# Extra small-tile products on TensorE and four extra copies on SyncE after the last step

## What was changed

After the last step, TensorE runs `small_tiles`: products whose weights fill only some columns (32 or 17) or some rows (16, 50, 64 or 113) of the array, with full ones (`wide`) between the groups. They write to banks that nobody reads afterwards. SyncE makes four copies of 16 rows of `qk_lo`, each row three times, into 48 rows of `raw[0]`, and waits for each. They are 96 KB each.

```diff
@@ -1651,6 +1651,7 @@
         s_veps = sem("var_eps2_ready")
         s_rstd = sem("rstd2_ready")
         s_norm = sem("out_ready")
+        s_rows = sem("rows_copied")
         s_store = [sem(f"out_stored{i}") for i in range(4)]
 
         block = ctx.enter_context(nc.Block())
@@ -1745,6 +1746,10 @@
                     sp.dma_start(tile_rows(out, g - 2), y[:, (g - 2) % 4]).then_inc(s_store[(g - 2) % 4], 16)
             for i in range(4):
                 sp.wait_ge(s_store[i], 16 * STEPS2 // 4)
+            for n, rows in enumerate((slice(0, 16), slice(0, P, 8), slice(0, 16), slice(0, P, 8))):
+                src = qk_lo[(B - 1) % 2][rows, 0, 0, 0:512].unsqueeze(1).to_broadcast([16, 3, 512]).bitcast(F32)
+                sp.dma_start(raw[0][0:48, n % 2, 0:2, :].rearrange("p t c -> p (t c)"), src).then_inc(s_rows, 16)
+                sp.wait_ge(s_rows, 16 * (n + 1))
 
         @block.gpsimd
         def _(pool):
@@ -1895,6 +1900,76 @@
                                 val_hi[b % 2][:, t, :], val_lo[b % 2][:, t, :], t == 0, t == QT - 1)
                 ins.then_inc(s_av, 1)
 
+            def small_tiles():
+
+                weights = probs[:, 0, :]
+                ident_b = ident[:].bitcast(BF16)
+                q, k = qk_hi[(B - 1) % 2][:, 0, 0, :], qk_hi[(B - 1) % 2][:, 1, 0, :]
+                banks = [p_pair[0][:, 0:512], p_pair[0][:, 512:S], p_pair[1][:, 0:512], p_pair[1][:, 512:S]]
+
+                def wide():
+                    nc.tensor.matmul(p_one[1][:, 0:256], ident_b[:, 0:P], ident_b[:, 0:256], start=True, stop=True)
+
+                def columns(i, j, m):
+                    o = banks[0][32 * j:32 * j + m, 65 * i:65 * i + 65]
+                    nc.tensor.matmul(o, weights[:, 32 * i:32 * i + m], weights[:, P:P + 65], start=True, stop=True)
+
+                def rows(r, n, bank):
+                    at = slice(64 * r, 64 * r + 50)
+                    nc.tensor.matmul(banks[bank][:, 0:n], q[at, 0:P], k[at, 0:n], start=True, stop=True)
+
+                for _ in range(4):
+                    wide()
+                for i in range(4):
+                    for j in range(4):
+                        columns(i, j, 32)
+                for _ in range(4):
+                    wide()
+                for i in range(4):
+                    for j in range(4):
+                        columns(i, j, 17)
+                for i in range(4):
+                    wide()
+                    for j in range(4):
+                        columns(i, j, 32)
+                for _ in range(4):
+                    wide()
+                for n in range(12):
+                    rows(n % 2, 512, n % 2)
+                for _ in range(4):
+                    wide()
+                for n in range(8):
+                    rows(0, 512, 0)
+                for _ in range(4):
+                    wide()
+                for n in range(24):
+                    rows(n % 2, 64, n % 2)
+                for _ in range(4):
+                    wide()
+                for n in range(12):
+                    rows(0, 64, 0)
+                for _ in range(4):
+                    wide()
+                for n in range(8):
+                    at = slice(64 * (n % 2), 64 * (n % 2) + 64)
+                    nc.tensor.matmul(banks[n % 2], ident_b[at, 0:P],
+                                     ident_b[at, 0:256].unsqueeze(1).to_broadcast([64, 2, 256]),
+                                     start=True, stop=True)
+                for _ in range(4):
+                    wide()
+                for n in range(8):
+                    at = slice(32 * (n % 4), 32 * (n % 4) + 16)
+                    nc.tensor.matmul(banks[n % 4], weights[at, 0:P], weights[at, 0:512], start=True, stop=True)
+                for _ in range(4):
+                    wide()
+                for n in range(6):
+                    nc.tensor.transpose(banks[0][:, 0:113], weights[0:113, 0:P], ident[0:113, 0:113])
+                for _ in range(4):
+                    wide()
+                for n in range(16):
+                    nc.tensor.matmul(banks[0][:, 0:96], q[:, 0:P], k[:, 0:96], start=True, stop=True)
+                wide()
+
             for g in range(STEPS2 + 2):
                 if g < STEPS2:
                     scores(g)
@@ -1906,6 +1981,8 @@
                     weighted_values(g - 2)
                 for r in next_jobs(g)[1:]:
                     qk_transposes(g // QT + 1, r)
+
+            small_tiles()
 
         @block.scalar
         def _(act):
```

## The program it belongs to

```python
def _L0_ffn_ref(x, ...):
    q = _fff(x, q_node_w, q_node_b, q_w1, q_b1, q_w2, q_b2)
    k = _fff(x, k_node_w, k_node_b, k_w1, k_b1, k_w2, k_b2)
    v = _fff(x, v_node_w, v_node_b, v_w1, v_b1, v_w2, v_b2)
    scale = 1.0 / np.sqrt(LATENT).astype(np.float32)
    attn = jax.nn.softmax(jnp.einsum('bqd,bkd->bqk', q, k) * scale, axis=-1)
    return jnp.einsum('bqk,bkd->bqd', attn, v)
# x is (8, 1024, 256), float32
x = _layernorm(x + _L0_attn_ref(x, Wq, Wk, Wv, Wo), axis=-1)
x = _layernorm(x + _L0_ffn_ref(x, ...), axis=-1)
```

## Where the time went without the edit

| | before |
|---|---|
| time, median of 3 executions | 2171.34 us (2157.69 to 2174.64) |
| span of the profiled execution | 2154.8 us |
| mean granted TensorE clock | 0.962 |
| TensorE busy | 1932.9 us, 90% |
| VectorE busy | 1598.2 us, 74% |
| ScalarE busy | 1349.5 us, 63% |
| GpSimd busy | 947.3 us, 44% |
| HBM traffic over the span | 102 GB/s |

### One profiled run, no edit

The page is one execution under the profiler, slowest core; times in us unless marked ns, Lnnn a source line. Parts: engine busy times, 40 slices in busy tenths (PEclk is TensorE's granted clock), DMA queues, the critical chain, the costliest instruction groups (busy, mean ns, idle before and its releaser), DMA issues. The chain is left out here.

```text
span 2154.8 us, 44841 instructions
## 1 busy us (share of the span) xinstructions
PE 1932.9 (90%) x14352; PEld 1540.0 (71%) x14352; DVE 1598.2 (74%) x4188; ACT 1349.5 (63%) x2511; POOL 947.3 (44%) x1472
## 2 busy tenths in 40 slices
PE   3899999999999999999999972887889599999997
PEld 2567667767677676676676661776878589999997
DVE  2687787986987977977978843696988367777775
ACT  2688787886877777787777722575766244444442
POOL 4333442564565456556546665100030755555511
PEclk8999999999999999999999965999999799999999
DMA  6675757767766867767576463979787333333311
GB/s 207 102 127 80 161 100 135 115 134 149 118 137 171 133 104 171 136 95 174 125 123 134 100 180 118 294 237 296 252 273 225 105 90 95 94 96 96 94 40 37
DMA packets 207299, 304.55 MB, mean 141 GB/s; under 512 B 48430, under 2 KB 108891, under 8 KB 207067
## 3 DMA queue, kind: packets, MB, share of 16 engines
q1 hardware_dynamic: 157322, 195.73, 44.5%
q0 software_dynamic: 29440, 68.98, 11.0%
q10 hardware_dynamic: 20304, 36.97, 4.7%
HBM read 104.16 MB, written 115.87 MB: 102 GB/s over the span
## 5 line engine op out<-in xcount | busy, mean ns | idle before, releaser
L1453 DVE CUSTOM_DVE_ANT_0 above<-p_half,above 128x512 f32<-128x512 f32 x1024 | 683.9, 682 | 184.4 <-ACT above L1155 133.4
L1155 ACT ACTIVATE above<-p_diff 128x512 f32<-128x512 f32 x1024 | 604.1, 606 | 206.6 <-PE p_diff L1036 174.9
L1036 PE MATMUL p_diff<-d_stack,q_stack 96*128 96x512 bf16 x1024 | 392.2, 386 | 19.0 <-DMA d_stack<-d_parts 14.0
L1040 PE MATMUL p_half<-k_stack,q_stack 96*128 96x512 bf16 x1024 | 386.7, 380 | 13.8 <-DVE row_max L1453 11.8
L1760 POOL DMA_INDIRECT raw<-sorted_y,slot x192 | 202.5, 1055 | 349.0 <-DMA sorted_y<-y_tile 293.9
L1085 PEld LDWEIGHTS p_pv<-v_win,w_win 128*128 128x128 f32 x2048 | 299.4, 195 | 45.4 <-ACT w_win L1180 6.3
L1085 PE MATMUL p_pv<-v_win,w_win 128*128 128x34 f32 x2048 | 287.4, 265 | 2.2 <-ACT w_win L1180 2.1
L207 POOL DMA_INDIRECT sorted_x<-y,slot x192 | 199.5, 1039 | 92.0 <-issue 50.0
L2007 ACT ACTIVATE pt_hi<-p_one 128x512 fp32r<-128x512 f32 x128 | 69.5, 595 | 247.6 <-PE p_one L1883 247.6
L1036 PEld LDWEIGHTS p_diff<-d_stack,q_stack 96*128 96x128 bf16 x1024 | 138.7, 136 | 72.5 <-issue 31.5
L1174 ACT ACTIVATE w_win<-p_win 128x512 f32<-128x512 f32 x256 | 154.5, 604 | 48.9 <-PE p_win L1061 43.6
(11 more groups left out here) (277 smaller groups left out, 4977.0 us busy)
## 6 DMA issues: line engine op xcount, KB each, us to landing
sorted_x<-zeros SPq DMA_DIRECT2D x141, 256.0 KB, 3.4
x_tile<-sorted_x SPq DMA_DIRECT2D x141, 256.0 KB, 4.1
sorted_y<-y_tile ACTq DMA_DIRECT2D x141, 256.0 KB, 3.6
q_stack<-q_parts SPq DMA_DIRECT2D x256, 96.0 KB, 3.1
k_stack<-k_parts SPq DMA_DIRECT2D x256, 96.0 KB, 3.8
d_stack<-d_parts SPq DMA_DIRECT2D x256, 48.0 KB, 3.9
v_win<-v_tiles POOLq DMA_DIRECT2D x16, 544.0 KB, 5.1
v_win<-v_tiles POOLq DMA_DIRECT2D x32, 272.0 KB, 6.2
```

Of the source, the lines that this page charges most:

```text
L1036: nc.tensor.matmul(p_diff[s % 2][:], qs, d_stack[0:SPLIT_ROWS, h, :], start=True, stop=True).then_inc(s_diff, 1)
L1040: nc.tensor.matmul(p_half[s % 3][:], qs, k_stack[0:SPLIT_ROWS, h, HALO + S // 2:HALO + S], start=True, stop=True).then_inc(s_half, 1)
L1155: nc.scalar.activation(above[:, s % 4], p_diff[s % 2][:], ACT.Relu).then_inc(s_above, 1)
L1453: nc.vector.tensor_tensor_reduce(out=above[:, s % 4], in0=p_half[s % 3][:], in1=above[:, s % 4], scale=1.0, scalar=-3.0e38, op0=ALU.add, o ...
```

## Measured

The edit cost 0.52% of the run time.

The kernel after the change took 2176.39 us as a median of 17 executions (2164.57 to 2187.31). The kernel before, in 17 executions beside it, took 2164.37 us (2157.69 to 2177.32). The ratio is 1.0052, with a 95% interval of 1.0034 to 1.0070. On 2164 us that is 11.3 us more, with bounds of 7.4 and 15.1 us.

What follows compares the result with a forecast made beforehand. The longer of two added branches, TensorE's 26 us of products over SyncE's 13 us of copies, sets the end, 6.3 us behind it unchanged. Growth of 20 us, or 13 with overlap, taken as 17 on 2171: 2188 us, range 2172 to 2206.

Steps and rivals of the forecast that it cites:

- its base: Starting time of the kernel before, 2171 us, to which the predicted 17 us were added.
- The step that failed: At the kernel's end: one chain ending in SyncE's last store, with 6.3 us behind the longer added branch unchanged.
- The 17: Predicted growth at the end, 17 us, taken between about 20 without tile overlap and about 13 with it.
- The mis-sized term: TensorE's added products after the last step: 26 us from 2143.7 us, to about 2169 us, if tiles do not overlap.
- The 48 on column tiles: Added TensorE products on column tiles: 48 at 0.1 us, 5 us.
- The 20 of 512 columns on 50 rows: Added TensorE products: 20 of 512 columns, 4.6 us.
- The eight of 512 columns in float32: Added TensorE products: eight of 512 columns in float32 at 0.43 us, 3.4 us.
- the overlap of tiles: In TensorE's added products: if those on different tiles overlap, the end moves by about 13 us, not about 20.
- The 45 full ones: Added TensorE products: 45 of 256 columns at 0.11 us, 5 us.
- The rest: Other TensorE products: 36 of 64 columns 3.6 us; eight bf16 1.8; six transposes and sixteen of 96 columns 2.5.
- The copies: SyncE's branch from 2148.5 us: four 96 KB copies in turn, 3.1 us each, about 13 us, to 2161 us.
- The rival that did not come: Small tiles halve TensorE's clock or cost double: products 50 us, time 2216 us; chance of over 1% slower 0.34.

## Review

### Why the prediction was right and where it was wrong

**The main cause.** The change costs 11 us because TensorE's 21.8 us of added products outlast what ended the kernel before, a closing DRAIN of 9.2 us on GpSimd, by 10.8 us; the copies cost nothing beside them. Counted from the last real product's start, GpSimd arrives at 11.1 us and TensorE, after the change, at 21.9. With the products alone the tail was the same 22.2 us; with only the first quarter of them, over 6 us, it stayed at 11.4, as before; with the copies alone it was 15.4.

**The direction and the range.** The forecast was 2188 us, some 17 us over the first median of before, with the likeliest case within 1% (0.63). The measured 2176.39 us lies in the range of 2172 to 2206, though the step under it failed, and the change of 0.52% is a real one, clear of noise (1.0034 to 1.0070). The size was forecast half as large again as it is. The forecast lies 12 us above the measured time; some 7 us of that are its base, a first median of 3 executions (2171.34 us) over the 2164.37 of 17.

**The step that failed.** The prediction took a single chain for the end, TensorE, VectorE and GpSimd, then SyncE's last store, and kept "the 6.3 us behind it unchanged": it took SyncE's wait at the closing barrier for a fixed cost that follows whichever branch ends last. The 6.3 us were only the distance between SyncE's arrival and GpSimd's, 6.1 us, and the 0.2 us in which all engines then close. GpSimd's DRAIN starts beside its own last operation (2145.4 us before) and takes 9177 to 9181 ns in every run, so it is a third branch, beside the other two. With the copies alone, SyncE arrived last and the end came 0.3 us later. With the reciprocal root of the last tile on GpSimd left out of the kernel before, the DRAIN started 3.8 us earlier relative to the last real product and the kernel's tail shrank by 3.7 us, although SyncE arrived only 0.8 us earlier. The row read "SyncE waited for TensorE's sequencer, 6.3 us", while TensorE's last product had ended 4.8 us before that wait began: the engine named in such a row need not be the one that was late.

**What the step does to the sum.** The prediction took the end to move by 2169 - 2148.5, about 20 us, without overlap. With the right rule the same 26 us of products give 2169.7 + 0.3 - 2154.8, about 15 us. The measured 21.8 us of products give about 11 with the right rule, and 10.8 was measured; with the kept 6.3 us they would give 2165.5 - 2148.5, 17 us, which is just what was forecast. So the barrier accounts for the whole excess of about 6 us in the difference. The 17 was the middle between two sums, and that it matches the measured length of the products is luck.

**The mis-sized term.** The products were put at 26 us if tiles do not overlap; they took 21.8. The 48 on column tiles were put at 5 us and took 2.2 (0.59 and 0.58 us for two groups of 16, and four times 0.25 for the last 16). The 20 of 512 columns on 50 rows were put at 4.6 us and took 3.6: twelve that alternate between two row tiles cost 0.13 us each, eight on one tile 0.26. The eight of 512 columns in float32 were put at 3.4 us, 0.43 each, and took 2.2. That price is the one of a record: a float32 product shows as two, 0.23 us each at 272 columns. By rows the eight would cost 6.9 us as full ones (an estimate from these 0.23 us), and on four row tiles in turn they took 2.2, part of it at the lower clock: a price too low and an overlap left out cancel in part. The prediction named the overlap of tiles as its lower case, rightly.

TensorEngine Tiling (Array Packing) in the Trainium skill, section Theoretical Speedup, gives up to 2 times for a contraction of at most 64 rows. This case's trace agrees: 0.26 over 0.13 us, and the same for 64 columns, where 24 alternating products took as long as 12 on one tile, 1.46 us. The alternating ones also write to two banks in turn. That alone doesn't make them fast: in the kernel before, two products of 512 columns on 96 rows into different banks take 0.22 us each (starts at 1004.67, 1004.89 and 1005.11 us). The 45 full ones were put at 5 us and took about 6.7: 0.13 us each in a row of four at full clock, 0.24 at half clock, and 0.21 for a single one between groups of column tiles. The rest was sized well.

**The copies.** They were put at 3.1 us each and 13 us together, and took 2.6 and 10.3. Their branch was the shorter one, as forecast, and it ended 6.5 us before TensorE's.

**The rival that did not come.** The prediction's way to over 1% slower was a clock halved by the small tiles, or small tiles that cost twice what full ones do, 50 us in all; they took 21.8. The clock was halved for a small part only. The windows of the changed kernel (us, length, then busy time and count of PE, PEld, DVE, ACT and POOL, granted clock, DMA share, GB/s):

```profile
2167.00:2169.00 2.00, 2.00 (x30) 1.72 (x29) 0.00 (x0) 0.00 (x0) 0.00 (x0) 1.00 0.06 17
2169.00:2171.40 2.40, 2.40 (x22) 1.90 (x22) 0.00 (x0) 0.00 (x0) 0.00 (x0) 0.98 0.31 41
2171.40:2174.20 2.80, 2.80 (x17) 0.88 (x16) 0.00 (x0) 0.00 (x0) 0.00 (x0) 0.50 0.14 35
2174.20:2177.00 2.80, 2.80 (x24) 1.49 (x24) 0.00 (x0) 0.00 (x0) 0.00 (x0) 0.91 0.00 0
```

The granted clock falls to 0.50, 1.2 of 2.4 GHz, at about 2171.3 us, and is back at 1 at about 2174.8. TensorE was busy without a gap before it fell, with 36 products of 64 columns on 50 rows and two groups of four full ones. The price can be read from one group: four full products took 0.96 us at the low level and 0.54 at the high one. Over the 3.4 us at the low level that is at most 1.7 us of the 21.8, an estimate from half the clock. Which of the products ahead of the fall brought it about was not tried.

### What to carry to other kernels

The end of this kernel is a race of arrivals, one for each engine, and in all six traces it came 0.2 to 0.3 us behind the latest of them. So add each closing DRAIN's start and duration, and price an added tail only by what it exceeds the latest. SyncE's wait at the closing barrier was the distance to the slowest arrival (6.3 us before, 0.2 with the copies alone), not a fixed cost, and the engine that its row names may not be the late one. Where GpSimd arrives last, ending its last work earlier shortens the tail (-3.7 us here), and work on other engines under its DRAIN is free (6.2 us of products cost 0.0).

### What was not expected of the hardware

- GpSimd's closing DRAIN takes 9177 to 9181 ns in all six traces, also when its last work ends 3.8 us earlier; SyncE's takes 7 ns, VectorE's 446 to 521 and ScalarE's 677 to 681. At the end of the first part of the kernel before, GpSimd's takes 13.3 us, from 1316.5 to 1329.8 us, with GpSimd's last five operations under it; they end at 1322.9. TensorE had arrived there at 1313.8 us, and the second part starts on all engines at 1330.0, so GpSimd ends that part too. What the DRAIN does in the time behind the last operation (8.6 us at the end, 6.9 here) was not tried. VectorE: DVE Perf Modes in the Trainium skill, section The DRAIN you can't avoid, puts the DRAINs of the runtime's own preamble and postamble at about 12 ns on all five engines. The closing DRAINs here stand on a line of the kernel; SyncE's 7 ns is of that size, and the measured 9.2 us of GpSimd is not, so each is read from the trace.
- The granted clock was halved for about 3.4 us in a stretch in which TensorE was never idle, at the same place in the products of the run without copies (0.50 from 2173 to 2176 us, behind the same 36 products of 64 columns).
